# A Mamba block with selective scan: diagonal matrices of B through DRAM, D*u on ScalarE, and stages spread over the scan

### What does this kernel compute?

```python
# x: (4, 512, 256), cond: (4, 512); D = 256, DI = 512, N = 16, DT_RANK = 64, 4 taps
ada = silu(cond) @ ada_w.T + ada_b
shift, scale, gate = split(ada, 3)
xn = layernorm(x) * (1 + scale) + shift
x_in, z = split(xn @ in_proj_w.T, 2)                 # 512 channels each
u = silu(causal_depthwise_conv(x_in, conv_w) + conv_b)
dt_r, B, C = split(u @ x_proj_w.T, [64, 80])
dt = softplus(dt_r @ dt_proj_w.T + dt_proj_b)
A = -exp(A_log)
for t in range(512):                                 # per channel d, state n
    h = h * exp(dt[t] * A) + (dt[t] * u[t]) * B[t]
    y[t] = sum_n h * C[t]
y = (y + u * D_param) * silu(z)
out = x + gate * (y @ out_proj_w.T)
```

### Which lines change?

- The diagonal matrices of batches 1 to 3 are no longer built on VectorE. A DRAM buffer is filled with zeros once; for each batch one DMA scatters B onto the diagonals there, and eight dense DMAs load the matrices. Batch 0 is built as before. `diag` has 10 slots instead of 16.
- D*u (`skip`) is a scaling in place on ScalarE, then a transpose into y with the identity; the diagonal matrices of D are gone.
- The convolution of chunks 1 and 3 of batch 0 moves from TensorE to VectorE taps; the opening is reordered, and one of the four z projections of batch 0 is done in it.
- For batches 1 to 3, ScalarE copies z and dt out of PSUM, and one silu over u, one over z and one softplus run per batch, each on 2,048 elements a partition.
- Stages are placed two positions apart, on whichever of the two banks comes free first. u and dt have 8 slots instead of 6, prod 4 instead of 3, yg_cols 2 instead of 1; dt*u has a tile of its own.

```diff
-    RS = 2 * SETS
-    RA, RH, RP = 6, 3, 3
-    RU, RT, RW = 6, 6, 6
+    RS = SETS + 2
+    RA, RH, RP = 6, 3, 4
+    RU, RT, RW = 2 * C, 2 * C, 6
     SUM_LAG = 4.3
-    WARM_UP = 22
-    PE_CONV = ((1, 3), (), (), ())
...
+        ROW = SETS * T
+        LANE_AT = LR * (ROW + STATES)
+        diag_dram = nc.dram_tensor("diag_dram", [LANES * LANE_AT], F32, kind="Internal").ap()
...
             for c in range(C):
                 put_stage(-94 + c, "in", c, 0, 0.1)
                 put(-93.5 + c, "act", "in", c, 0)
-                if c in PE_CONV[0]:
-                    put_stage(-90 + 0.5 * c, "conv", c, 0, 0.1)
-                    put(-88.4 + c, "act", "silu_first", c, 0)
-                else:
-                    for delay in range(1, TAPS):
-                        put(-93 + c + 0.1 * delay, "dve", "tap", c, 0, delay)
-                    put(-88.4 + c, "act", "silu_first", c, 0)
-            put(-88, "pe", "ada", 1, 0)
-            put(-85.3, "act", "ada", 1, 0)
-            put(-85, "pe", "ada_t", 1, 0)
-            put_stage(-86, "xp", 0, 0, 0.1)
-            put(-85.2, "dve", "xp", 0, 0)
-            put(-85, "sp", "xp", 0, 0)
-            put(-85.4, "act", "softplus_table")
+                for delay in range(1, TAPS):
+                    put(-93 + c + 0.1 * delay, "dve", "tap", c, 0, delay)
+                put(-92.4 + c, "act", "silu_first", c, 0)
+            put(-90.5, "pe", "ada", 1, 0)
+            put(-90.3, "act", "ada", 1, 0)
+            put(-87.1, "pe", "ada_t", 1, 0)
+            put(-86.5, "dve", "ada_gate")
+            put_stage(-88, "z", 0, 0, 0.1)
+            put(-89.41, "act", "z", 0, 0)
+            for c, pos in enumerate((-90, -89, -87.2, -87)):
+                put(pos, "pe", "xp", 0, 0, c)
+            put(-86, "dve", "xp", 0, 0)
+            put(-86, "sp", "xp", 0, 0)
+            put(-86, "act", "softplus_table")
...
             for c in range(1, C):
                 put(0.5 + 2 * c, "pool", "dtu", c, 0)
-                put_stage(3 + 2.5 * c, "du", c, 0)
-                put(3.6 + 2.5 * c, "act", "du", c, 0)
-            for k in range(KT):
-                put_stage((1.2, 2, 4.2, 5)[k], "z", k, 0, 0.3)
-                put(3.1 + 0.1 * k, "act", "z", k, 0)
-            put(3, "act", "silu_table")
-            put(3.6, "act", "exp_table")
+                put_shared(4 + 2.5 * c, "du", c, 0, 1.2)
+            for k in range(1, KT):
+                put_shared(2 * k - 0.9, "z", k, 0, 1.5, pace=0.3)
...
         def prologue(front, b):
             first = b == 1
-            ln = -86.5 if first else front - 6
+            def pair(p):
+                return front + 2 * p + (6.1 if first else 1.1)
+            ln = -85.5 if first else front - 6
             put(ln, "dve", "stats", 0, b)
             put(ln + (0.5 if first else 2), "pool", "rstd", 0, b)
             put(0.5 if first else ln + 4, "dve", "xh", 0, b)
-            xt = front + (6 if first else 2)
             for i in range(DC):
-                put_stage(xt + i, "xt", i, b)
-                put(xt + i + 1.5, "act", "xt", i, b)
-            pace = 5.5 if first else 6.5
-            in_x = front + (9 if first else 5)
+                put_shared(pair(i), "xt", i, b, 1.5)
+            if b + 1 < BATCHES:
+                put(pair(2), "sp", "load_x", b + 1)
             for c in range(C):
-                put_stage(in_x + pace * c, "in", c, b, 0.7)
-                put(in_x + pace * c + 2, "act", "in", c, b)
-                if c in PE_CONV[b]:
-                    put_stage(in_x + pace * c + pace / 2, "conv", c, b, 0.7)
-                    put(in_x + pace * c + pace / 2 + 3.5, "act", "conv", c, b)
-                else:
-                    for delay in range(1, TAPS):
-                        put(in_x + pace * c + 2.6 + 0.3 * delay, "dve", "tap", c, b, delay)
-            silu = front + 32
-            put(silu, "act", "silu_table")
-            for half in range(2):
-                put(silu + 0.1 + 0.1 * half, "act", "silu_u", half, b)
+                put_shared(pair(2 + 2 * c), "in", c, b, 3.5, pace=2)
+            put_shared(pair(13), "xp", 0, b, 7.4, pace=2)
+            put_shared(pair(17), "bct", 0, b, 1.2)
+            put(pair(17) + 1.2, "sp", "scatter", 0, b)
+            for c in range(C):
+                put_shared(pair(18 + c), "dt", c, b, 1.5)
+            soft = pair(21) + 2.4
+            put(soft, "act", "softplus_table")
+            put(soft + 0.1, "act", "softplus", 0, b)
+            put(soft + 0.2, "act", "exp_table")
+            for c in range(C):
+                put(soft + 2 + 1.7 * c, "pool", "dtu", c, b)
+                put_shared(soft + 4 + 1.7 * c, "du", c, b, 1.2)
             for k in range(KT):
-                put_stage(silu + (-1.3, -0.4, 2.4, 3.3)[k], "z", k, b, 0.3)
-                put(silu + 0.4 + 0.1 * k, "act", "z", k, b)
-            put(silu + 0.9, "act", "exp_table")
-            put_stage(silu + 4, "xp", 0, b, 0.7)
-            put(silu + 7.5, "act", "xp", 0, b)
-            put(silu + 8.5, "sp", "xp", 0, b)
-            put_stage(silu + 8.5, "bct", 0, b)
-            put(silu + 9.5, "act", "bct", 0, b)
-            soft = silu + 11
-            put(soft, "act", "softplus_table")
-            for c in range(C):
-                put_stage(soft + (-2.2, -1.4, 1.2, 2)[c], "dt", c, b)
-                put(soft + 0.1 + 0.1 * c, "act", "dt", c, b)
-                put(soft + 3 + 1.5 * c, "pool", "dtu", c, b)
-                put_stage(soft + 6 + 1.5 * c, "du", c, b)
-                put(soft + 7.5 + 1.5 * c, "act", "du", c, b)
-            put(soft + 0.9, "act", "exp_table")
+                put_shared(pair(22 + 2 * k), "z", k, b, 2.2)
+            for s in range(SETS):
+                put(front + 48 + 0.1 * s if s < 2 else front + 50 + 2 * (s - 2) + 2, "sp", "diag", s, b)
...
+        def silu_at(b):
+            return b * U + (29 if b == 0 else 24 if b + 1 < BATCHES else 8)
+        def silu(b):
+            pos = silu_at(b)
+            put(pos, "act", "silu_table")
             if b + 1 < BATCHES:
-                put(soft + 10.6, "sp", "load_x", b + 1)
-            for s in range(SETS):
-                put(silu + 13.3 + STATES * s, "dve", "diag", s, b)
+                put(pos + 0.1, "act", "silu_u", 0, b + 1)
+            put(pos + 0.2, "act", "silu_z", 0, b)
+            put(pos + 0.3, "act", "exp_table")
         def epilogue(front, b):
             for i in range(DC):
-                put_stage(front + 10 + 3.5 * i, "o", i, b, 0.8)
-                put(front + 14 + 3.5 * i, "dve", "o", i, b)
-                put(front + 15 + 3.5 * i, "sp", "o", i, b)
+                put_shared(front + (21.1, 43.3)[i], "o", i, b, 3.8, "dve")
...
+        free = [-80, -80]
+        bank_no = {}
+        for pos, _, kind, j, b, lag, reader, pace in sorted(waiting):
+            no = bank_no[kind, j, b] = free.index(min(free))
+            pos = max(pos, free[no] + 0.1)
+            put_stage(pos, kind, j, b, pace)
+            free[no] = pos + lag
+            put(pos + lag, reader, kind, j, b)
+            if kind == "in":
+                for delay in range(1, TAPS):
+                    free[no] = pos + lag + 0.5 + 0.3 * delay
+                    put(free[no], "dve", "tap", j, b, delay)
...
+        diagonals = bass.AP(diag_dram.tensor, 0, [[ROW + STATES, P], [LR * STATES, SETS * KT], [1, STATES]])
+        def stored_diag(s):
+            return bass.AP(diag_dram.tensor, s * T, [[LANE_AT, LANES], [ROW, LR], [1, T]])
+        def loads_of(slot, b):
+            return sum(no % RS == slot for no in range(SETS, b * SETS))
...
+            sp.wait_ge(diag_zero, 1)
+            for s in range(SETS):
+                sp.dma_start(stored_diag(s), diag[:, SETS].rearrange("p k t n -> p (k t n)")).then_inc(diag_zeroed, 16)
...
+                elif what[0] == "scatter":
+                    b = what[2]
+                    sp.wait_ge(taken["bct"], b + 1)
+                    sp.wait_ge(diag_zeroed, 16 * SETS)
+                    for i in range(RS):
+                        if loads_of(i, b):
+                            sp.wait_ge(diag_loaded[i], 16 * loads_of(i, b))
+                    sp.dma_start(diagonals, bc_rows[:].rearrange("p s k n -> p (s k) n")).then_inc(diag_scattered, 16)
+                elif what[0] == "diag":
+                    s, b = what[1:]
+                    no = b * SETS + s
+                    if s == 0:
+                        sp.wait_ge(diag_scattered, 16 * b)
+                    if no >= RS:
+                        was = no - RS
+                        sp.wait_ge(dbu_ready, (was // SETS * C + C - 1) * SETS + was % SETS + 1)
+                    sp.dma_start(diag[:, no % RS].rearrange("p k t n -> p (k t n)"), stored_diag(s)).then_inc(diag_loaded[no % RS], 16)
...
+                    pe.wait_ge(du_scaled, q + 1)
+                    if q == 1:
+                        pe.wait_ge(taken["dt"], 1)
+                    elif q >= 2:
```

(169 more changed lines are left out.)

100 lines of the change are left out of this document (33 added, 67 removed).

### What did one profiled run look like?

One profiled execution on the slowest core, in us unless ns is written; L12 is line 12 of the kernel. 1 busy time (PEld: TensorE's weight loads), 2 busy tenths in 40 slices (PEclk: granted clock), 3 DMA queues, 4 the chain that ended last, 5 costly groups with the idle time before them and its releaser, 6 DMA issues.

```text
span 503.8 us, 9054 instructions
## 1 busy us (share of the span) xinstructions
PE 455.1 (90%) x3692; PEld 329.7 (65%) x3692; DVE 393.1 (78%) x415; ACT 282.4 (56%) x398; POOL 335.8 (67%) x157
## 2 busy tenths in 40 slices
PE   4899889989898799989988699988989799999986
PEld 4244557765686675666667577566668677788873
DVE  3132979976699985897589997887667997899991
ACT  3244875576764463447686464347777564466620
POOL 4000677765679775667489795576568997699990
PEclk8897999999979799999999899999998999999999
DMA  8305400000005410100002430110000440200001
GB/s 265 141 1 163 174 1 2 1 1 0 5 1 195 139 45 23 64 0 1 4 1 93 159 126 2 42 43 1 1 4 1 168 169 2 85 1 1 1 2 42
DMA packets 11657, 27.31 MB, mean 54 GB/s; under 512 B 1824, under 2 KB 4512, under 8 KB 11616
## 3 DMA queue, kind: packets, MB, share of 16 engines
q1 hardware_dynamic: 11616, 26.74, 15.4%
HBM read 24.51 MB, written 2.23 MB: 53 GB/s over the span
## 4 chain that ended last, share of the span: by engine, by line
PE 58%; POOL 14%; DVE 11%; ACT 7%; issue 7%; DMA 1%; POOLq 1%; DVEq 0%; SPq 0%; ACTq 0%
PE dbu_ps L618 16%; PE y_ps L631 15%; POOL prod L463 13%; DVE h L847 7%; PE work_ps L543 5%; PE work_ps L575 4%; PE work_ps L532 4%; PE work_ps L548 3%; ACT d_a L757 2%; PE dbu_ps L575 1%; PE dbu_ps L538 1%; PE work_ps L556 1%; POOL x_sb L387 1%; PE y_ps L597 1%; DVE diag L826 1%
## 5 line engine op out<-in xcount | busy, mean ns | idle before, releaser
L463 POOL TENSOR_TENSOR prod<-h,c_rep 128x1024 f32<-128x1024 f32 x127 | 303.6, 2403 | 126.9 <-PE y_ps L631 77.0
L847 DVE TENSOR_TENSOR_SCAN h<-d_a,dbu_ps 128x512 f32<-128x512 f32 x256 | 292.6, 1198 | 31.7 <-PE dbu_ps L618 31.0
L757 ACT ACTIVATE d_a<-dt,a_neg 128x512 f32<-128x512 f32 x256 | 178.3, 719 | 110.3 <-DVE h L847 110.2
L618 PEld LDWEIGHTS dbu_ps<-diag,dtu_rows 64*128 64x128 f32 x2048 | 131.2, 192 | 69.5 <-issue 35.1
L618 PE MATMUL dbu_ps<-diag,dtu_rows 64*128 64x128 f32 x2048 | 155.7, 290 | 21.9 <-DVE h L847 21.5
L631 PE MATMUL y_ps<-ident,prod 128*128 128x128 f32 x1024 | 142.3, 283 | 1.3 <-POOL prod L463 1.2
L631 PEld LDWEIGHTS y_ps<-ident,prod 128*128 128x128 f32 x1024 | 113.0, 143 | 23.1 <-issue 8.0
L826 DVE TENSOR_TENSOR diag<-ident_lane,bc_rows 128x512 f32<-128x512 f32 x32 | 42.4, 1327 | 0.0
L814 DVE SCALAR_TENSOR_TENSOR u<-work_ps,vec,u 128x511 f32<-128x511 f32 (+2 forms) x36 | 26.6, 740 | 6.0 <-ACT u L703 5.3
L543 PE MATMUL work_ps<-w_z,xn 128*128 128x512 f32 x64 | 29.3, 597 | 1.5 <-ACT sz L719 1.5
L863 DVE TENSOR_TENSOR sz<-y_ps,sz 128x512 f32<-128x512 f32 x16 | 11.0, 687 | 19.2 <-PE y_ps L631 18.9
(11 more groups left out here) (94 smaller groups left out, 268.1 us busy)
## 6 DMA issues: line engine op xcount, KB each, us to landing
c_rep<-c_dram SPq DMA_DIRECT2D x32, 512.0 KB, 4.5
x_sb<-in_x_rows SPq DMA_DIRECT2D x4, 512.0 KB, 3.9
xt_sb<-in_x_cols SPq DMA_DIRECT2D x4, 512.0 KB, 3.6
out_cols<-xt_sb SPq DMA_DIRECT2D x8, 256.0 KB, 2.1
diag<-in_ada_w SPq DMA_DIRECT2D x3, 512.0 KB, 6.3
w_x<-in_in_x_w SPq DMA_DIRECT2D x1, 512.0 KB, 6.7
w_z<-in_in_z_w SPq DMA_DIRECT2D x1, 512.0 KB, 8.7
w_out<-in_out_w SPq DMA_DIRECT2D x1, 512.0 KB, 9.4
```

What stands on the lines that cost most here:

```text
L463: nc.gpsimd.tensor_tensor(prod[:, g % RP].rearrange("p n t -> p (n t)"), h[:, g % RH].rearrange("p n t -> p (n t)"), c_rep[:, j, :], ALU.m ...
L618: op = nc.tensor.matmul(bank[:, k * P:(k + 1) * P], lhsT=rows[lane, k, :], rhs=diag[lane, (b * SETS + j) % RS, k].rearrange("p t n -> p (t ...
L757: nc.scalar.activation(d_a[:, i % RA, :], dt[:, q % RT, :], ACT.Exp, scale=a_neg[:, a_col:a_col + 1]).then_inc(da_ready, 1)
L847: nc.vector.tensor_tensor_scan(h[:, g % RH, n, :], d_a[:, i % RA, :], dbu, 0.0, ALU.mult, ALU.add).then_inc(scan_done, 1)
```

### How fast was the old version?

| | before |
|---|---|
| median of 3 runs | 507.13 us (504.02 to 508.2) |
| the profiled execution's own time | 505.77 us |
| its span in the trace | 503.8 us |
| mean granted TensorE clock | 0.966 |
| TensorE busy | 455.1 us (90%) |
| VectorE busy | 393.1 us (78%) |
| GpSimd busy | 335.8 us (67%) |
| ScalarE busy | 282.4 us (56%) |
| DMA queue of transfers | 11,616 packets, 26.74 MB, 15.4% |

### Did it help?

Run time went up by 3.6%.

| | before | after |
|---|---|---|
| median of 3 runs | 507.13 us | 524.12 us (523.67 to 526.29) |
| ratio after / before | | 1.036, 95% interval 1.028 to 1.044 |
| span of the profiled execution | 503.8 us | 524.4 us |
| mean granted TensorE clock | 0.966 | 0.928 |
| TensorE / VectorE / GpSimd / ScalarE busy | 455.1 / 393.1 / 335.8 / 282.4 us | 448.6 / 372.2 / 323.0 / 294.9 us |

The kernel is slower by 3.6%, although TensorE, VectorE and GpSimd all work less. So the time went into waiting.

A forecast was written before the change was run, and what follows sets the result against it. VectorE and TensorE were taken to set the pace in turn while scans run, with TensorE's 48.7 us idle as ceiling. 507 less 16 (VectorE's saving) less 5 (opening) gave 486 us, range 471 to 500 us.

The forecast's parts named there:

- The scatter and the loads of a batch were placed some 20 us apart: Batches 1 to 3: one scatter and eight loads per batch, 12 positions apart, some 20 us at roughly 1.7 us a scan.
- The sum: Whole kernel: 507 us before, less 16 for VectorE's saving and 5 for the opening, gives 486 us.
- The strongest way to the other side: Scatter's 8-byte pieces and dense loads delay first dbu, 10 us in three batches; ScalarE holds exps; about 516 us; slower: 0.07.
- 16 us from VectorE's saving: Scans: 24 of 32 diagonal builds leave VectorE, 24 x 1.327 = 31.9 us, about half reaching the end.
- 5 us in the opening: Opening: 8.7 us leaves the chain, less about 3.7 for six more taps on VectorE, partly under the input projections.
- the two convolutions and the second ada product: Opening: two convolutions on TensorE (6.85 us) and the second ada product (1.82 us) leave the chain.
- ScalarE has room: ScalarE, 56% busy, gets D*u and separate silu and softplus passes, and was said to have room for them.

### Why was the prediction wrong?

It was to be 486 us, 21 less than before; 524.1 was measured. The main cause: the zero fills of the DRAM buffer and the loads of the diagonal matrices have an outermost dimension of 2 and moved their bytes at a DMA share of 0.14 and 52 GB/s, which fits two of the sixteen DMA engines (2/16 = 0.125). With each of them issued as two transfers of 64 rows, with the same bytes, the kernel took 476.2 us, 0.938 of before.

The Trainium skill, "DMA: Bandwidth & Descriptors", section "Why a DMA increments its semaphore by 16 and not by 1", says that a transfer uses the largest number of engines, up to 16, that divides the slowest dimension (other than 1) of both access patterns. By that rule the fills get two engines and 64 or 128 rows get sixteen; the traces agree: share 0.14 with 2 outermost (20 to 60 us, the fill alone), 0.93 with 64 and 0.85 with 128 (14 to 26 us, where the fill ran beside loads of weights).

Step by step:

- **The scatter and the loads of a batch were placed some 20 us apart, and the loads were given no time of their own.** This is the step that failed. The queue was reckoned in positions of the schedule, never in how long eight loads take or what stands behind them, and the copies of C share the queue with them. A matrix of 256 KB at the 52 GB/s of the fill is an estimated 5 us, so some 40 us for the eight of a batch. With the loads alone issued as two transfers of 64 rows each, the span fell from 524.4 to 493.6 us, some 10 us for each of the three batches, and TensorE's 26.5 us of waits for diagonal matrices were gone.
- **The sum left out the fill.** It counted a scatter and eight loads per batch, not the 2 MB of zeros written once. That fill stands ahead of batch 0's copies of C on the queue, and with 2 outermost it cost 20 us: with the fills alone issued as two transfers of 64 rows the span was 504.2 instead of 524.4 us. In the changed kernel the scans stopped for 20.25 us because the products waited for C. The omission would have cost little otherwise: the first copy of C was issued at 32.3 us with fills and loads of 64 rows, and at 31.5 us in a kernel without any fill.
- **The strongest way to the other side**, late first dbu products in three batches, had the right place and nearly the right size for the loads (10 us at each of three batches), but named the 8-byte pieces of the scatter. A scatter landed in 6.9 us, and with it unchanged and the fills and loads in transfers of 64 rows, scans waited 29.5 us for dbu, less than the 31.0 before the change. The fill was missing there too, so it gave 516 and not 524. That it came so near is luck.
- **16 us from VectorE's saving** was too much. With all diagonal matrices built on VectorE and the rest of the change kept the kernel took 486.1 us, 9.9 above the 476.2 with transfers of 64 rows. The 24 builds cost 23.9 us there, not 24 x 1.327 = 31.8: 14 of them took 0.66 or 0.67 us. The stretch from the first scan to the last was 436.5 us before, 430.0 with the builds on VectorE and 420.0 with transfers of 64 rows. So the scans' part of the kernel did give 16.5 us in all, near the 16 by chance: 10.0 from the builds and 6.5 from the spread stages, D*u on ScalarE and cheaper builds (32.7 us for all 32, against 42.4 before) together; no run told these apart.
- **5 us in the opening** was too little: the first scan started at 51.3 us before and at 37.3 us after, 14 us earlier. The part that the prediction named, the two convolutions and the second ada product (the conditioning projection) leaving the chain, came out as forecast: from the first input projection to the copy of xdbl it was 19.4 us and became 14.9. But the input projections already started 6.4 us earlier, at 14.5 instead of 20.9 us. The first ada product no longer waits behind the transposes of x: its eight products started from 7.8 to 10.8 us and took 592 ns each, where they had started from 13.0 to 17.5 us with a median of 715 ns. The granted clock from 10 to 20 us was 0.70 before, when TensorE had stood idle for 4.89 us ahead of the transposes, and 1.00 after, when the longer warm-up ran on until the ada product; no run tells the warm-up from the order. The other 3 us came behind the copy of xdbl, where the clock was 0.67 before (40 to 50 us) and 1.00 after (30 to 40 us). None of the 14 us reached the end of the kernel as changed: it was spent waiting for C.
- **ScalarE has room** was right for the exps only: scans waited 0.3 us for one in the changed kernel and 3.1 us with transfers of 64 rows, with passes of 1.9 us for silu and softplus. But the single silu over z held up the multiplication of y by it, and VectorE stood still for 13.0 us in the changed kernel and for 15.0 us with transfers of 64 rows, in three places of up to 5.2 us. Before the change no such multiplication waited for ScalarE. What that wait costs at the end no run shows.

So the compute part of the change gave more than was forecast: 31 us by medians with transfers of 64 rows (476.2, where the kernel before took 507.4 in the same series), against 21. The error was to cost the new transfers by positions alone, and the fill not at all.

### What carries over to other kernels?

Look at the outermost dimension of every DMA, not only at its bytes: an access pattern that leads with a 2 should be cut into transfers whose rows lead (48 us less here, 524.1 to 476.2), or laid out with one pitch for all 128 rows, as was done for the fills alone. A DMA that is off the path in time can still hold the path by standing ahead of something urgent on its queue; look for issue times of several us where 0.3 us is usual, and for a DMA share that stays near a small multiple of 1/16, as 0.14 did here. Count one-time work of a new scheme (here the zero fill) in the sum.

### What did the runs show of the hardware?

- Doubling the number of transfers is no cure: with each fill cut in two in time and 2 still outermost, the fills took 40.98 us to issue instead of 31.52.
- Behind transfers with 2 outermost the issuing engine itself is held, and so are transfers that did not change: a copy of C took 5.1 us to issue and 16.4 us to land in the median and up to 7.9 us to issue, where it had taken 0.32 and 4.5 us before the change. With transfers of 64 rows it took 0.33 and 4.9 us.
- The same build of a diagonal matrix on VectorE took 0.67 us at 46.47 us in the changed kernel, while GpSimd stood still, and 1.84 us at 50.69 us with fills and loads in transfers of 64 rows, where GpSimd multiplied without a pause. In that last kernel a build that began at 41.05 us, 0.23 us ahead of a product on GpSimd, took 0.67 us, and the product took 2.65 us where the next ones took 2.35. The Trainium skill, "SBUF — State Buffer", section "SBUF: two separate sides", says that VectorE operations with two SBUF inputs and GpSimd operations that read SBUF share one pair of ports as an exclusive lock. That agrees with these rows; no run was made for it. A duration taken from a mean of such an operation therefore carries its neighbour's load with it.
- A pause in the feed costs twice: behind the waits TensorE's granted clock was 0.50 to 0.71 of full speed in ten-us windows, its lower level of 1.2 GHz for part of them and, at 0.50, for the whole of two, and 16 dbu products took 2.08 us instead of 1.16.
